# One VectorE instruction per head for bias, negation and maximum of the first attention's scores; the third group's copies on VectorE

## The chip, the cores and the metric

The kernel runs on one core of one Trainium2 chip. The metric is the time of one execution in microseconds (us) on the device, as the median of several runs; smaller is better. In the rows below the engines are PE (TensorE, matrix products), PEld (its weight loads), DVE (VectorE), ACT (ScalarE), POOL (GpSimd) and SP (SyncE, which issues the transfers).

## What is computed

Four layers run one after the other on an input of 4 sequences, 256 tokens and 512 features, all in 32-bit floats: attention 0, a gated feed-forward layer, attention 1 and a linear layer, each with a residual and a layer norm behind it. Only attention 0 is touched. It has 32 query heads of 16 features and one shared key and value head, and adds a slope times a distance to each score:

```python
b, s, h = hidden_states.shape                      # 4, 256, 512
q = (hidden_states @ Wq).reshape(b, s, NUM_HEADS, HEAD_DIM)   # 32 heads of 16
kv = hidden_states @ Wkv
k, v = (kv[..., :HEAD_DIM], kv[..., HEAD_DIM:])
scores = jnp.einsum('bqhd,bkd->bhqk', q, k) * scale
bias = slopes[:, None, None] * (pos[None, None, :] - pos[None, :, None])
scores = jnp.where(causal[None, None], scores + bias[None], -jnp.inf)
attn = jax.nn.softmax(scores, axis=-1)
out = jnp.einsum('bhqk,bkd->bqhd', attn, v).reshape(b, s, h)
return out @ Wo
...
x = _layernorm(x + _L0_attn_ref(x, ...), axis=-1)
```

## The kernel before

Each engine has its own program of instructions in order, and the engines wait for one another by semaphores that count up. Attention 0 is the first block of the program (the first 238 us of the span); the next block starts when it is done.

Work is staged by sequence b (0 to 3) and, inside a sequence, by chunk of four heads (c = 0 to 7; `NC0` is 8, `QH` is 4). On each engine a function `work(b, steps, before, more)` writes out the eight steps; sequences 1 and 2 run as two rounds of a hardware loop (`Fori`), on VectorE too. `g` counts chunks over all sequences. The tokens are split into two halves of 128 queries: group 1 (the later queries, four heads by 256 keys, buffers `ps_s1`, `sc1`, `p1`) and group 0 (the earlier queries, which see 128 keys only, `ps_s0`, `sc0`, `p0`). A chunk passes through the engines like this:

- PE writes the scores to PSUM, `scores1` (two banks, two heads each, L725, L727) and `scores0` (one bank, L734, L735), one step ahead of the rest. There is one PSUM buffer for each, so PE waits until VectorE has read the scores before.
- VectorE, in step c: adds the bias (`bias`, masked where causal) to all four heads of group 1 (L592) and group 0 (L595), writing to SBUF; takes the negated maximum of group 1 (L601); takes the reciprocal of the sums of the chunk before (L607); takes the negated maximum of group 0 (L610).
- ScalarE: `exp(score - max)` head by head, with the sum (L477): four heads of group 1, then four of group 0.
- GpSimd: multiplies by the reciprocals (L438).
- PE: transposes the result in three groups (`transposed`, n = 0, 1, 2; L763), two steps behind, into two PSUM banks. The three groups are copied to SBUF: the first two by ScalarE (L502). The third (`pt_k0[..., 0, :]`) is copied by ScalarE between the two halves of its exponentials when c is even (L512), and by VectorE when c is odd (L614).
- PE: multiplies by the values (`outputs`, L776, L779), three steps behind, as the first work of its step; it waits for all three copies. Every second step VectorE takes the low part of the result (L619), which the next `outputs` waits for.

Around this, at fixed steps, lie the next sequence's projections. On VectorE: `q_low` of the second half at the end of step 0 (L550), the copy of the values at the end of step 1 (L623), `v_copies` in step 2, the residual in step 5, `x_low` at the end of step 5 (L542), the layer norm of the sequence before at the end of step 6 (L250 to L270), `q_low` at the head of step 7 and `k_low` at its end (L556). PE starts the first scores of the next sequence when `k_low` is done. In the first sequence VectorE also splits the output weights in step 2 (L536).

The counts that PE waits for are written as functions (`act_copies`, `dve_copies`). The functions that the diff touches:

Of the kernel before, what the change touches and what calls it, by code (L numbers as in the profile page):

```python
# [23 lines left out]
ACT = mybir.ActivationFunctionType  # L24
ALU = mybir.AluOpType
AX = mybir.AxisListType.X

P = 128
S, B, D = 4, 256, 512
NT = S * B // P  # L30
KC = D // P
# [6 lines left out]
QH = 4  # L38
NC0 = H0 // QH
# [253 lines left out]
def attention0(nc, sh, hidden, wq, wkv, wo, ffn, ln_w, latent, dec_w, dec_b):  # L293
# [4 lines left out]
    with ExitStack() as ctx:  # L298
        sb = lambda n, s, d=F32: ctx.enter_context(nc.sbuf_tensor("a0_" + n, s, d))
        ps = lambda n, s: ctx.enter_context(nc.psum_tensor("a0_" + n, s, F32))  # L300
        sem = lambda n: ctx.enter_context(nc.semaphore("a0_" + n))
# [9 lines left out]
        bias = sb("bias", [P, H0, B])  # L311
# [7 lines left out]
        sc1, sc0 = sb("sc1", [P, 2, QH, B]), sb("sc0", [P, 2, QH, P])  # L319
        nmax1, nmax0 = sb("nmax1", [P, 2, QH]), sb("nmax0", [P, 2, QH])  # L320
# [11 lines left out]
        ps_t = ps("ps_t", [P, 2, 512])  # L332
# [10 lines left out]
        k_ps, kb_hi, kb_lo, v_ps, v_sb = sem("k_ps"), sem("kb_hi"), sem("kb_lo"), sem("v_ps"), sem("v_sb")  # L343
        vt_ps, vt_sb = sem("vt_ps"), sem("vt_sb")
        s1_ps, s0_ps = sem("s1_ps"), sem("s0_ps")
        s1_sb, s0_sb = sem("s1_sb"), sem("s0_sb")
        max1, max0 = sem("max1"), sem("max0")
        exp1, exp0 = sem("exp1"), sem("exp0")
        rinv_sb, norm1, norm0 = sem("rinv_sb"), sem("norm1"), sem("norm0")
# [15 lines left out]

        def act_copies(b, c):

            return 5 * KC * b + 5 * (c // 2) + 3 * (c % 2)

        def dve_copies(b, c):  # L370
            return KC * b + c // 2

        def q_bank(k):

# [76 lines left out]
        def _(act):  # L451
# [20 lines left out]
            def exponentials(g, c, t, p, s, nmax, ready, done, reused):  # L472
                if reused:
                    act.wait_ge(pt_ps, 3 * g - 3 - t)
                act.wait_ge(ready, g + 1)
                for j in range(QH):
                    last = nc.scalar.activation(p[:, c % 2, j, :], s[:, c % 2, j, :], ACT.Exp,  # L477
                                                bias=nmax[:, c % 2, j:j + 1], accum_out=rsum[:, c % 2, t, j:j + 1])
                last.then_inc(done, 1)

# [6 lines left out]
            def work(b, steps, before, more):  # L487
                for c in steps:
                    g = NC0 * b + c
                    lagging = c < NC0 + 2 and (before or c >= 2)  # L490
                    if more and c == NC0 - 1:
                        q_high(b + 1, 0)
                    if not before and c == 1:
                        act.wait_ge(wo_in, 16)
                        nc.scalar.activation(wo2[0][:], wo_raw[:], ACT.Copy).then_inc(w_hi, 1)
                    if (before or c >= 4) and c % 2 == 0:
                        act.wait_ge(pv_ps, KC * b + c // 2 - 1)
                        nc.scalar.activation(ot2[0][:, (c // 2 - 2) % KC, :], ps_o[:, 0:B], ACT.Copy).then_inc(ot_hi, 1)
                    if lagging:
                        for n, dst in enumerate((pt_k0[:, c % 2, :, 1, :], pt_k1[:, c % 2, :, :])):  # L500
                            act.wait_ge(pt_ps, 3 * g - 6 + n + 1)
                            nc.scalar.activation(dst, ps_t[:, (c + n) % 2, :].rearrange("p (j n) -> p j n", j=QH),  # L502
                                                 ACT.Copy).then_inc(pt_act, 1)
                    if more and c == 5:
                        x_high(b + 1)
                    if more and c == NC0 - 1:
                        k_high(b + 1)
                    if c < NC0:
                        exponentials(g, c, 1, p1, sc1, nmax1, max1, exp1, before or c >= 2)
                    if lagging and c % 2 == 0:  # L510
                        act.wait_ge(pt_ps, 3 * g - 6 + 3)
                        nc.scalar.activation(pt_k0[:, c % 2, :, 0, :],  # L512
                                             ps_t[:, c % 2, :].rearrange("p (j n) -> p j n", j=QH), ACT.Copy).then_inc(pt_act, 1)
                    if c < NC0:
                        exponentials(g, c, 0, p0, sc0, nmax0, max0, exp0, before or c >= 2)
                    if more and c == NC0 - 1:
                        q_high(b + 1, 1)
# [13 lines left out]
        def _(dve):  # L531
# [39 lines left out]
            def residual(b):  # L571
                for t in range(2):
                    dve.wait_ge(wo_ps, 2 * b + t + 1)
                    out = tile(b, t) if isinstance(b, int) and b == S - 1 else res[:, t, :]
                    nc.vector.tensor_tensor(out, ps_y[:, t, :], tile(b, t), ALU.add).then_inc(res_sb, 1)

            def norm(b):
                dve.wait_ge(res_sb, 2 * b + 2)
                layer_norm_looped(nc, own, lambda: dve.wait_ge(rstd_sb, b + 1), tmp, [res[:, t, :] for t in range(2)],
                                  [tile(b, t) for t in range(2)], var_sb)  # L580

            def work(b, steps, before, more):
                for c in steps:
# [1 line left out]
                    if more and c == NC0 - 1:  # L585
                        q_low(b + 1, 0)
                    if c < NC0:
                        heads = slice(QH * c, QH * c + QH)
                        dve.wait_ge(s1_ps, g + 1)
                        if before or c >= 2:  # L590
                            dve.wait_ge(exp0, g - 1)
                        nc.vector.tensor_tensor(sc1[:, c % 2, :, :], ps_s1[:].rearrange("p k (j n) -> p (k j) n", j=2),  # L592
                                                bias[:, heads, :], ALU.add).then_inc(s1_sb, 1)
                        dve.wait_ge(s0_ps, g + 1)
                        nc.vector.tensor_tensor(sc0[:, c % 2, :, :], ps_s0[:].rearrange("p (j n) -> p j n", j=QH),  # L595
                                                bias[:, heads, P:B], ALU.add).then_inc(s0_sb, 1)
                    if before and c == 5:
                        residual(b - 1)
                    if c < NC0:
                        dve.wait_ge(s1_sb, g + 1)  # L600
                        nc.vector.tensor_reduce(nmax1[:, c % 2, :], sc1[:, c % 2, :, :], op=ALU.max, axis=AX,  # L601
                                                negate=True).then_inc(max1, 1)
                    if c <= NC0 and (before or c >= 1):
                        dve.wait_ge(exp0, g)
                        if before or c >= 3:
                            dve.wait_ge(norm0, g - 2)
                        nc.vector.reciprocal(rinv[:, (c - 1) % 2, :, :], rsum[:, (c - 1) % 2, :, :]).then_inc(rinv_sb, 1)  # L607
                    if c < NC0:
                        dve.wait_ge(s0_sb, g + 1)
                        nc.vector.tensor_reduce(nmax0[:, c % 2, :], sc0[:, c % 2, :, :], op=ALU.max, axis=AX,  # L610
                                                negate=True).then_inc(max0, 1)
                    if c < NC0 + 2 and (before or c >= 2) and c % 2 == 1:
                        dve.wait_ge(pt_ps, 3 * g - 6 + 3)
                        nc.vector.tensor_copy(pt_k0[:, c % 2, :, 0, :],  # L614
                                              ps_t[:, c % 2, :].rearrange("p (j n) -> p j n", j=QH)).then_inc(pt_dve, 1)
# [44 lines left out]
            own.settle()  # L660
            dve.wait_ge(x_in, 16)
            work(0, STEPS, False, True)
            with dve.Fori(1, S - 1) as b:
                own.enter(b - 1, 10)
                work(b, STEPS, True, True)
                own.leave(S - 2)
            work(S - 1, STEPS, True, False)
            work(S - 1, TAIL, True, False)
            residual(S - 1)
# [2 lines left out]
        def _(pe):  # L672
# [46 lines left out]

            def scores1(g, c):  # L720

                if not (isinstance(g, int) and g == 0):
                    pe.wait_ge(s1_sb, g)
                for j2 in range(2):
                    nc.tensor.matmul(ps_s1[:, j2, :], q2[:, c, P:2 * P], kb2[0][:, 2 * j2:2 * j2 + 2, :],  # L725
                                     start=True, stop=False)
                    last = nc.tensor.matmul(ps_s1[:, j2, :], q2[:, c, P:2 * P], kb2[1][:, 2 * j2:2 * j2 + 2, :],  # L727
                                            start=False, stop=True)
                last.then_inc(s1_ps, 1)

            def scores0(g, c):
                if not (isinstance(g, int) and g == 0):
                    pe.wait_ge(s0_sb, g)
                nc.tensor.matmul(ps_s0[:], q2[:, c, 0:P], kb2[0][:, :, 0:P], start=True, stop=False)  # L734
                nc.tensor.matmul(ps_s0[:], q2[:, c, 0:P], kb2[1][:, :, 0:P], start=False, stop=True).then_inc(s0_ps, 1)  # L735

# [6 lines left out]
            def transposed(b, c, n):  # L743
# [9 lines left out]
                if n == 2:  # L753
                    pe.wait_ge(pt_act, act_copies(b, c) + 1)
                elif n == 0 and not first:
                    pe.wait_ge(pt_act, act_copies(b, c) - c % 2)
                elif not first and c % 2 == 1:
                    pe.wait_ge(pt_act, act_copies(b, c))
                elif not first:
                    pe.wait_ge(pt_dve, dve_copies(b, c))  # L760
# [5 lines left out]
            def outputs(b, c):  # L766

                e = c % 2
                pe.wait_ge(pt_act, act_copies(b, c + 1))
                if e == 1:  # L770
                    pe.wait_ge(pt_dve, dve_copies(b, c + 1))
                elif not (isinstance(b, int) and b == 0 and c == 0):
                    pe.wait_ge(ot_lo, KC * b + c // 2)
                rows = [ps_o[2 * DH0 * j:2 * DH0 * j + 2 * DH0, :] for j in range(QH)]
                for j in range(QH):
# [1162 lines left out]
```

## Time and profile before

| | |
|---|---|
| median of 3 runs | 930.73 us (930.19 to 930.79) |
| profiled execution, its own time | 928.88 us |
| its span | 927.1 us |
| PE, DVE, ACT busy over the span | 91%, 77%, 48% |
| attention 0 | about 0 to 238 us of the span |

The span is what the profiler saw from the first to the last instruction; the execution's own time is longer by what lies around it. Shares over the whole span mix four layers; attention 0 has to be read from its own stretch. A row of the timeline gives the start, the duration, the engine, the line, the operation and the tiles; two rows of one engine can overlap a little, so the distance from one start to the next (the pitch) is what an instruction takes from its engine, and the duration is a little longer. In brackets stands the idle time ahead of it and what ended it.

### The profile page before, as it was taken

Reading aid. Unit: us, or ns where it says so; the run is one execution under the profiler, and the core shown is the slowest. Engines: PE = TensorE matmul, PEld = TensorE weight load, DVE = VectorE, ACT = ScalarE, POOL = GpSimd, SP = SyncE. Lnnn points to the kernel's source line nnn. Section 1 sums busy time; section 2 is a strip of 40 time slices with the busy share of each in tenths; the row PEclk is TensorE's granted clock in tenths of the full one; section 3 lists DMA queues with packets and bytes.
Section 4 is the critical chain, followed back from the end, with each engine's and each line's share of the span. In section 5 each row is a group of like instructions: output and inputs, shape, how many; then the busy total and the mean of one; then the engine's idle time right before and its main releaser. Section 6 shows DMA issues by size and latency. Waiting matters only on the chain.

```text
span 927.1 us, 13686 instructions
## 1 busy us (share of the span) xinstructions
PE 847.0 (91%) x4816; PEld 701.9 (76%) x4816; DVE 712.9 (77%) x991; ACT 447.9 (48%) x1108; POOL 392.3 (42%) x275
## 2 busy tenths in 40 slices
PE   5689989897899999999989999999979988999987
PEld 4467767674688888888877888888868776888866
DVE  5878888886675545655469988888898999899875
ACT  3698989896433335333445233333433422334314
POOL 1344544455030000000128666665576656666534
PEclk9899999998999999999999999999999998999999
DMA  8000000000133223432313232223213331331102
GB/s 287 24 23 2 24 1 0 0 2 1 58 102 101 89 85 115 138 119 84 109 68 114 82 140 91 101 110 113 99 61 114 114 114 69 117 116 50 48 1 91
DMA packets 19872, 73.60 MB, mean 79 GB/s; under 512 B 3825, under 2 KB 3825, under 8 KB 15857
## 3 DMA queue, kind: packets, MB, share of 16 engines
q1 hardware_dynamic: 19824, 72.99, 22.4%
q8 instruction: 28, 0.46, 0.2%
q14 instruction: 20, 0.16, 0.1%
HBM read 70.88 MB, written 2.10 MB: 79 GB/s over the span
## 4 chain that ended last, share of the span: by engine, by line
PE 32%; DVE 11%; issue 3%; POOL 2%; ACT 1%; DMA 1%; DVEq 0%; POOLq 0%; SPq 0%; ACTq 0%
PE banks L281 10%; PE banks L282 10%; PE banks L283 10%; DVE a_sc L1542 2%; DVE early L1535 2%; PE banks L1798 2%; DVE a_o L1600 1%; POOL a_wp1l L1312 1%; DVE a_o L1642 1%; DVE early L1600 1%; DVE a_wsum L1594 1%; DVE a_o L1645 1%; DMA a_p_raw<-wproj 1%; DVE a_otl L1546 1%; POOL a_wq0l L177 0%
## 5 line engine op out<-in xcount | busy, mean ns | idle before, releaser
L438 POOL TENSOR_TENSOR a_p<-a_p,a_rinv 128x1024 f32<-128x1024 f32 x64 | 94.6, 1499 | 124.2 <-DVE a_rinv L607 124.2
L177 POOL TENSOR_TENSOR a_wq0l<-a_q_raw,a_wq0h 128x768 fp32r<-128x768 f32 x32 | 62.8, 1977 | 140.2 <-ACT a_wq0h L149 140.2
L477 ACT ACTIVATE a_p<-a_sc,a_nmax 128x256 f32<-128x256 f32 (+1 forms) x256 | 112.9, 448 | 14.9 <-DVE a_nmax L601 13.9
L1063 DVE SCALAR_TENSOR_TENSOR f_gated<-f_th,banks 128x512 f32<-128x512 f32 x28 | 19.2, 687 | 91.3 <-ACT f_th L973 91.3
L177 POOL TENSOR_TENSOR a_wq1l<-a_q_raw,a_wq1h 128x768 fp32r<-128x768 f32 x32 | 63.2, 1989 | 53.7 <-ACT a_wq1h L149 53.7
L1535 DVE TENSOR_TENSOR early<-banks,early 128x1536 f32<-128x1536 f32 (+2 forms) x48 | 58.6, 1220 | 19.1 <-PE banks L283 17.1
L973 ACT ACTIVATE f_th<-banks 128x512 f32<-128x512 f32 x28 | 16.7, 598 | 111.3 <-PE banks L283 111.3
L929 POOL TENSOR_TENSOR f_ln_rstd<-f_ln_ve,mhalf 128x2 f32<-128x2 f32 x4 | 2.8, 697 | 143.7 <-DVE f_ln_ve L215 143.7
L763 PE MATMUL a_ps_t<-ident,a_p 128*128 128x128 f32 x384 | 56.5, 285 | 3.7 <-ACT a_pt_k L502 3.7
L1392 ACT ACTIVATE a_oth<-banks 128x512 fp32r<-128x512 f32 x48 | 28.8, 600 | 63.5 <-PE banks L1798 63.5
L1542 DVE TENSOR_REDUCE a_sc<-early 128x12 f32<-128x1536 f32 (+2 forms) x48 | 58.2, 1212 | 0.6
L763 PEld LDWEIGHTS a_ps_t<-ident,a_p 128*128 128x128 f32 x384 | 44.5, 145 | 15.8 <-issue 10.1
L1312 POOL TENSOR_TENSOR a_wp1l<-a_p_raw,a_wp1h 128x512 fp32r<-128x512 f32 x32 | 45.5, 1457 | 12.1 <-ACT a_wp1h L1388 12.1
L477 ACT ACTIVATION_READ_ACCUMULATOR a_p<-a_sc,a_nmax 128x1 f32 x256 | 49.5, 193 | 0.0
L1798 PE MATMUL banks<-ident,a_o 128*128 128x128 f32 x192 | 30.2, 281 | 19.3 <-DVE a_otl L1546 13.8
L1450 ACT ACTIVATE early<-banks 128x512 f32<-128x512 f32 x16 | 9.6, 597 | 73.0 <-PE banks L283 73.0
L281 PE MATMUL banks<-a_wq0h,a_xh 128*128 128x512 f32 x108 | 44.5, 412 | 0.0
L281 PE MATMUL banks<-f_nh,f_gu0h 128*128 128x512 f32 x112 | 43.8, 391 | 0.4 <-DVE f_nl L1028 0.3
L592 DVE TENSOR_TENSOR a_sc<-a_ps_s,a_bias 128x1024 f32<-128x1024 f32 x32 | 39.0, 1219 | 6.1 <-PE a_ps_s L727 5.6
L283 PE MATMUL banks<-f_nh,f_gu0l 128*128 128x512 f32 x112 | 43.6, 389 | 0.0
L282 PE MATMUL banks<-f_nl,f_gu0h 128*128 128x512 f32 x112 | 43.6, 389 | 0.0
L281 PE MATMUL banks<-f_nh,f_gu1h 128*128 128x512 f32 x112 | 43.6, 389 | 0.0
(327 smaller groups left out, 2893.9 us busy)
## 6 DMA issues: line engine op xcount, KB each, us to landing
a_q_raw<-wqkv SPq DMA_DIRECT2D x15, 1536.0 KB, 6.2
a_p_raw<-wproj SPq DMA_DIRECT2D x16, 1024.0 KB, 4.9
gu_raw<-ffn SPq DMA_DIRECT2D x28, 512.0 KB, 4.1
early<-ffn SPq DMA_DIRECT2D x28, 256.0 KB, 2.6
a_xs<-hidden SPq DMA_DIRECT2D x4, 512.0 KB, 3.3
x<-hidden SPq DMA_DIRECT2D x1, 2048.0 KB, 13.9
out<-x SPq DMA_DIRECT2D x8, 256.0 KB, 2.0
a_q_raw<-wqkv SPq DMA_DIRECT2D x4, 384.0 KB, 3.4
```

The source lines that it names most:

```text
L177: self.nc.gpsimd.tensor_tensor(self.wq2[e][1][:, kc, :], self.q_raw[:, kc, :], self.wq2[e][0][:, kc, :].bitcast(F32), ALU.subtract).then_i ...
L281: nc.tensor.matmul(out, a[0], b[0], start=first, stop=False, skip_group_check=True)
L282: nc.tensor.matmul(out, a[0], b[1], start=False, stop=False, skip_group_check=True)
L283: return nc.tensor.matmul(out, a[1], b[0], start=False, stop=last, skip_group_check=True)
L438: nc.gpsimd.tensor_tensor(p[:, c % 2, :, :], p[:, c % 2, :, :], spread(rinv[:, c % 2, t, :], 2, p.shape[-1]), ALU.mult).then_inc(done, 1)
L477: last = nc.scalar.activation(p[:, c % 2, j, :], s[:, c % 2, j, :], ACT.Exp, bias=nmax[:, c % 2, j:j + 1], accum_out=rsum[:, c % 2, t, j:j ...
L592: nc.vector.tensor_tensor(sc1[:, c % 2, :, :], ps_s1[:].rearrange("p k (j n) -> p (k j) n", j=2), bias[:, heads, :], ALU.add).then_inc(s1_ ...
L763: last = nc.tensor.transpose(ps_t[:, (c + n) % 2, P * j:P * j + P], src, sh.ident[:])
L1312: nc.gpsimd.tensor_tensor(wp2[e][1][:, j, :], raw, wp2[e][0][:, j, :].bitcast(F32), ALU.subtract).then_inc(wp_lo, 1)
L1535: nc.vector.tensor_tensor(prod[:, 0:s, :, :], spread(ps_p[:, Q_BANK[s], :].rearrange("p (j d) -> p j d", j=QG), 1, s), spread(kv[:, e, 0:s ...
L1542: nc.vector.tensor_reduce(sc[:, s - 1, 1:s + 1, :], prod[:, 0:s, :, :], op=ALU.add, axis=AX).then_inc(sc_sb, 1)
L1798: last = nc.tensor.transpose(t_bank(n, s)[:, P * j:P * j + P], o[:, s - 1, j, :], sh.ident[:])
```

## The change

Bias, negation and maximum become one instruction for each head and group, `tensor_tensor_reduce`: it writes `-(score + bias)` to SBUF and the smallest of these values, which is the negated maximum, to `nmax`. ScalarE's exponential takes its input times -1 in return, and waits head by head. The separate adds and reductions (four instructions in each step) go; eight come. PE's `scores1` waits for the first two heads ahead of its first bank and for the others ahead of the second; `scores0` waits for all four heads of group 0. Group 0's instructions now stand behind the reciprocal, and the third group's copy is done by VectorE in every step, behind them. On VectorE the loop over sequences 1 and 2 is written out.

```diff
         def act_copies(b, c):
-            return 5 * KC * b + 5 * (c // 2) + 3 * (c % 2)
+            return 2 * (NC0 * b + c)
         def dve_copies(b, c):
-            return KC * b + c // 2
+            return NC0 * b + c
...
             def exponentials(g, c, t, p, s, nmax, ready, done, reused):
-                act.wait_ge(ready, g + 1)
                 for j in range(QH):
-                    last = nc.scalar.activation(p[:, c % 2, j, :], s[:, c % 2, j, :], ACT.Exp,
+                    act.wait_ge(ready, QH * g + j + 1)
+                    last = nc.scalar.activation(p[:, c % 2, j, :], s[:, c % 2, j, :], ACT.Exp, scale=-1.0,
                                                 bias=nmax[:, c % 2, j:j + 1], accum_out=rsum[:, c % 2, t, j:j + 1])
...
-                    if lagging and c % 2 == 0:
-                        act.wait_ge(pt_ps, 3 * g - 6 + 3)
-                        nc.scalar.activation(pt_k0[:, c % 2, :, 0, :],
-                                             ps_t[:, c % 2, :].rearrange("p (j n) -> p j n", j=QH), ACT.Copy).then_inc(pt_act, 1)
...
+            def negated(out, scores, slopes, least):
+                return nc.vector.tensor_tensor_reduce(out, scores, slopes, -1.0, 3.0e38, ALU.add, ALU.min, least)
...
-                        nc.vector.tensor_tensor(sc1[:, c % 2, :, :], ps_s1[:].rearrange("p k (j n) -> p (k j) n", j=2),
-                                                bias[:, heads, :], ALU.add).then_inc(s1_sb, 1)
-                        dve.wait_ge(s0_ps, g + 1)
-                        nc.vector.tensor_tensor(sc0[:, c % 2, :, :], ps_s0[:].rearrange("p (j n) -> p j n", j=QH),
-                                                bias[:, heads, P:B], ALU.add).then_inc(s0_sb, 1)
+                        for j in range(QH):
+                            negated(sc1[:, c % 2, j, :], ps_s1[:, j // 2, B * (j % 2):B * (j % 2) + B],
+                                    bias[:, QH * c + j, :], nmax1[:, c % 2, j:j + 1]).then_inc(max1, 1)
                     if before and c == 5:
                         residual(b - 1)
-                    if c < NC0:
-                        dve.wait_ge(s1_sb, g + 1)
-                        nc.vector.tensor_reduce(nmax1[:, c % 2, :], sc1[:, c % 2, :, :], op=ALU.max, axis=AX,
-                                                negate=True).then_inc(max1, 1)
...
                     if c < NC0:
-                        dve.wait_ge(s0_sb, g + 1)
-                        nc.vector.tensor_reduce(nmax0[:, c % 2, :], sc0[:, c % 2, :, :], op=ALU.max, axis=AX,
-                                                negate=True).then_inc(max0, 1)
-                    if c < NC0 + 2 and (before or c >= 2) and c % 2 == 1:
+                        dve.wait_ge(s0_ps, g + 1)
+                        for j in range(QH):
+                            negated(sc0[:, c % 2, j, :], ps_s0[:, P * j:P * j + P], bias[:, QH * c + j, P:B],
+                                    nmax0[:, c % 2, j:j + 1]).then_inc(max0, 1)
+                    if c < NC0 + 2 and (before or c >= 2):
                         dve.wait_ge(pt_ps, 3 * g - 6 + 3)
                         nc.vector.tensor_copy(pt_k0[:, c % 2, :, 0, :],
...
-            with dve.Fori(1, S - 1) as b:
-                own.enter(b - 1, 10)
+            for b in range(1, S - 1):
                 work(b, STEPS, True, True)
-                own.leave(S - 2)
...
             def scores1(g, c):
-                if not (isinstance(g, int) and g == 0):
-                    pe.wait_ge(s1_sb, g)
                 for j2 in range(2):
+                    if not (isinstance(g, int) and g == 0):
+                        pe.wait_ge(max1, QH * g - 2 + 2 * j2)
...
             def scores0(g, c):
                 if not (isinstance(g, int) and g == 0):
-                    pe.wait_ge(s0_sb, g)
+                    pe.wait_ge(max0, QH * g)
```

The waits of `transposed` and `outputs` on the copies follow the new owners: `outputs` now waits for VectorE's third copy in every step.

## Rows read from the trace of the kernel before

**Rows 1.** Busy time by engine in one stretch (us, instructions), clock share, transfers.

```profile
140.00:160.00 20.00, 18.98 (x148) 14.44 (x150) 16.66 (x28) 18.33 (x68) 11.47 (x8) 1.00 0.00 0
```

**Rows 2.** Timeline of VectorE, all of step 2 of sequence 2.

```profile
138.28 0.42 DVE L623 COPY a_vt<-a_ps_y 128x256 f32<-128x256 f32 x1 [1.13 <-PE a_ps_y L283]
138.62 1.22 DVE L592 TENSOR_TENSOR a_sc<-a_ps_s,a_bias 128x1024 f32<-128x1024 f32 x1
139.75 0.68 DVE L595 TENSOR_TENSOR a_sc<-a_ps_s,a_bias 128x512 f32<-128x512 f32 x1
140.35 1.21 DVE L601 TENSOR_REDUCE a_nmax<-a_sc 128x4 f32<-128x1024 f32 x1
141.47 0.19 DVE L607 RECIPROCAL a_rinv<-a_rsum 128x8 f32<-128x8 f32 x1
141.58 0.63 DVE L610 TENSOR_REDUCE a_nmax<-a_sc 128x4 f32<-128x512 f32 x1
142.13 0.42 DVE L619 TENSOR_TENSOR a_otl<-a_ps_o,a_oth 128x256 fp32r<-128x256 f32 x1
142.47 0.28 DVE L565 COPY a_v<-a_ps_y 128x32 f32<-128x32 f32 x2
142.66 1.22 DVE L592 TENSOR_TENSOR a_sc<-a_ps_s,a_bias 128x1024 f32<-128x1024 f32 x1
```

**Rows 3.** Groups by line, VectorE, 0 to 230 us (busy, mean ns; idle before).

```profile
L592 DVE TENSOR_TENSOR a_sc<-a_ps_s,a_bias 128x1024 f32<-128x1024 f32 x32 | 39.0, 1219 | 6.1 <-PE a_ps_s L727 5.6
...
L614 DVE COPY a_pt_k<-a_ps_t 128x512 f32<-128x512 f32 x15 | 10.3, 686 | 8.6 <-PE a_ps_t L763 8.6
```

**Rows 4.** Groups by line, ScalarE, 0 to 230 us.

```profile
L477 ACT ACTIVATION_READ_ACCUMULATOR a_p<-a_sc,a_nmax 128x1 f32 x256 | 49.5, 193 | 0.0
...
L512 ACT ACTIVATE a_pt_k<-a_ps_t 128x512 f32<-128x512 f32 x16 | 9.3, 580 | 0.4 <-PE a_ps_t L763 0.4
```

**Rows 5.** Who waited for whom, 0 to 230 us: total us, times, longest.

```profile
ACT a_p L477 <- DVE a_nmax L601: 13.9, 14, 4.4
...
PE a_ps_o L776 <- ACT a_pt_k L512: 10.0, 8, 2.4
```

**Rows 6.** Timeline of PE: starts that matter in sequences 0, 2 and 3.

```profile
54.53 0.64 PE L776 MATMUL a_ps_o<-a_pt_k,a_v 128*32 128x256 f32 x8 [1.74 <-ACT a_pt_k L512]
...
130.44 0.60 PE L763 MATMUL a_ps_t<-ident,a_p 128*128 128x128 f32 x4
...
133.12 0.64 PE L776 MATMUL a_ps_o<-a_pt_k,a_v 128*32 128x256 f32 x8 [0.92 <-ACT a_pt_k L512]
...
136.13 0.48 PE L734 MATMUL a_ps_s<-a_kbh,a_q 128*128 128x512 f32 x1
...
144.21 0.64 PE L776 MATMUL a_ps_o<-a_pt_k,a_v 128*32 128x256 f32 x8 [0.70 <-ACT a_pt_k L512]
...
222.61 1.08 PE L776 MATMUL a_ps_o<-a_pt_k,a_v 128*32 128x256 f32 x8 [4.17 <-DVE a_pt_k L614]
```

**Rows 7.** Timeline of VectorE: starts that matter in sequences 0 and 2.

```profile
52.11 1.21 DVE L592 TENSOR_TENSOR a_sc<-a_ps_s,a_bias 128x1024 f32<-128x1024 f32 x1
...
60.49 1.22 DVE L592 TENSOR_TENSOR a_sc<-a_ps_s,a_bias 128x1024 f32<-128x1024 f32 x1
...
127.53 1.22 DVE L592 TENSOR_TENSOR a_sc<-a_ps_s,a_bias 128x1024 f32<-128x1024 f32 x1 [1.45 <-PE a_ps_s L727]
...
131.50 1.41 DVE L550 TENSOR_TENSOR a_q<-a_ps_y,a_q 64x512 fp32r<-64x512 f32 x2
...
159.13 0.69 DVE L614 COPY a_pt_k<-a_ps_t 128x512 f32<-128x512 f32 x1 [1.46 <-PE a_ps_t L763]
...
169.61 1.41 DVE L550 TENSOR_TENSOR a_q<-a_ps_y,a_q 64x512 fp32r<-64x512 f32 x2
...
175.18 1.65 DVE L556 SCALAR_TENSOR_TENSOR a_kbl<-a_ps_y,a_own_rows,a_kbh 128x256 fp32r<-128x256 f32 x4
...
178.18 1.23 DVE L592 TENSOR_TENSOR a_sc<-a_ps_s,a_bias 128x1024 f32<-128x1024 f32 x1 [1.36 <-PE a_ps_s L727]
```

More of the change, by code:

```diff
@@ L345, in attention0 @@
         s1_ps, s0_ps = sem("s1_ps"), sem("s0_ps")
-        s1_sb, s0_sb = sem("s1_sb"), sem("s0_sb")
         max1, max0 = sem("max1"), sem("max0")
@@ L587, in work @@
                     if c < NC0:
-                        heads = slice(QH * c, QH * c + QH)
                         dve.wait_ge(s1_ps, g + 1)
@@ L755, in transposed @@
                 elif n == 0 and not first:
-                    pe.wait_ge(pt_act, act_copies(b, c) - c % 2)
-                elif not first and c % 2 == 1:
                     pe.wait_ge(pt_act, act_copies(b, c))
@@ L769, in outputs @@
                 pe.wait_ge(pt_act, act_copies(b, c + 1))
-                if e == 1:
-                    pe.wait_ge(pt_dve, dve_copies(b, c + 1))
-                elif not (isinstance(b, int) and b == 0 and c == 0):
+                pe.wait_ge(pt_dve, dve_copies(b, c + 1))
+                if e == 0 and not (isinstance(b, int) and b == 0 and c == 0):
                     pe.wait_ge(ot_lo, KC * b + c // 2)
```

## The prediction, written before the result was known

> **What bounds the kernel now.** I first read the stretches. In attention 0 three engines are nearly full at once: in the 20 us from 140, PE is busy 18.98, ACT 18.33, DVE 16.66, at full clock [rows 1]. So no engine's sum sets the time; the order in which they wait for one another does. The list of waits names the hand-overs: ACT's exponentials wait 13.9 us for the negated maxima, and PE's `outputs` wait 10.0 us for ACT's copy of the third group [rows 5], which stands behind four exponentials. Last I followed the timelines. A whole sequence takes 50.65 us, from 127.53 to 178.18 [rows 7], and the work that sets it runs: first add of step 0, maximum, exponentials, ACT's copy, `outputs` of step 1 at 133.12 after 0.92 idle [rows 6], PE's step 1, the values' copy at 138.28, the adds and maximum of step 2 [rows 2], exponentials, ACT's copy, `outputs` at 144.21 after 0.70 idle [rows 6], then PE without a pause until it releases VectorE's copy at 159.13; from there VectorE alone (step 6, the layer norm, `q_low` at 169.61, step 7, `k_low` at 175.18), and PE's first scores up to 178.18 [rows 7]. The end of attention 0 releases the next block, which has its first weights already, so I pass what is won there on to the end in full.
>
> **The change part by part.** VectorE's four instructions take 1.13 + 0.60 + 1.12 + 0.55 = 3.40 us of a step by their pitch; the reciprocal takes 0.11, the low part 0.34, and the third copy 0.60 like the other 512 elements [rows 2]. 512 more elements cost 0.53, so an element costs 1.04 ns and an instruction 0.07 besides.
>
> The new instruction isn't in this trace. Its main part should be 256 x 1.04 ns + 0.07 = 0.335 us, or 0.20 for 128 elements: 4 x (0.335 + 0.20) = 2.14 us a step. Open is what the minimum costs that it hands out. Below: nothing, if it is written along the way. Above: 193 ns each, the full duration of ACT's reads of its accumulator [rows 4], 8 x 0.193 = 1.54. Between them I take a tiny VectorE instruction: two copies of 32 elements go by in 0.19 [rows 2], 0.095 each, 0.06 without their elements. That is 8 x 0.06 = 0.5, so 2.64 us a step, 0.40 for a head of group 1 and 0.26 for one of group 0; bounds 2.14 and 3.68. VectorE wins 0.76 in each step, and gives 0.60 back in each even step for the copy.
>
> The Trainium skill (VectorE: DVE Perf Modes, section on the TRN2 errata) says that each instruction pays a fixed cost, so that many small ones lose; it gives 120 cycles from PSUM. As an estimate by that page the eight would take 2.60 and the four 3.57 us, a gain of 0.97 instead of 0.76, which would make the total some 3 us better; the pitch here shows a smaller fixed part, 0.07 instead of 0.125, and the row decides.
>
> ACT loses one copy (580 ns by duration) in each of 16 even steps [rows 4]; the exponentials' factor and satisfied waits head by head I cost at nothing, since the exponential ahead of each covers them. Exponentials now start when the first head is ready, one instruction into the step, where they waited for add, add and maximum. Writing out VectorE's loop I cost at nothing: it is issued ahead of work that lasts.
>
> Two orders get worse. `scores1` and `scores0` of the next step were released by the adds; now by the last new instruction on each bank, and group 0's stand behind group 1's and the reciprocal: 1.6 + 0.11 + 1.04 = 2.75 us into the step instead of 1.73. And VectorE's copy waits for PE's third transposes, with `q_low`, `k_low`, the norm and the next step queued behind it.
>
> Walked through one middle sequence with 0.40 and 0.26 (times as in the rows):
>
> - Steps 0 and 1. `outputs` of step 1 no longer waits for ACT: 0.92 idle gone on PE. But VectorE's copy can start only when PE's third transposes of step 0 end (130.44 + 0.60 = 131.04 [rows 6]); copy and low part take it to 131.98, so `q_low` starts 0.48 later than its 131.50 [rows 7], and step 1's first head at 133.42. Group 0 is done at 133.42 + 2.75, and with 0.1 for the signal (my allowance) PE sees it at 136.27, and `scores0`, which ran at 136.13 [rows 6], waits for it: 0.14 later. Everything up to the values' copy and step 2 is 0.14 later. The idle that went comes back as this wait.
> - Step 2. `outputs` loses its 0.70 idle [rows 6]; 0.1 goes to the later `scores0`. Now 0.6 earlier.
> - Steps 3 to 5. PE runs through: 0.6 earlier at VectorE's copy (159.13) [rows 7].
> - Step 6: -0.76 for the eight, +0.60 for the copy ahead of the norm: `q_low` 0.76 earlier. Step 7 has its copy on VectorE already: another -0.76. ACT's `k_high` ends just ahead of this, so `k_low` and the next sequence start 1.5 earlier.
>
> So -1.5 each for sequences 1 and 2: -3.0. If ACT's `k_high` isn't in time, step 7 gives 0.3 less in each.
>
> Sequence 0 has the larger holes: PE's `outputs` of step 5 waits for ACT until 54.53, 1.74 idle [rows 6]. VectorE reaches step 5 at 52.11 now [rows 7]. With 0.76 won in each of five steps, 1.2 given back in two, and PE's transposes in between holding it up, I put that at 51.0. `outputs` can start right there, 3.5 earlier; PE's step, the copy and `x_low` follow as before, and step 6 starts at 57.0 instead of 60.49 [rows 7]. Steps 6 and 7 win 0.76 each, with the copy of step 6 hidden behind the wait for `q_high`: -1.5. Together about -4.9.
>
> Last sequence and tail: `outputs` of the first tail step waits for the copy of step 7 (222.61, 4.17 idle [rows 6]). Step 6 wins little there, as the copy sits in front of the norm; step 7 wins its 0.76; ACT, two copies lighter, frees the last transposes earlier. I take -1.2.
>
> Sum: -4.9 - 3.0 - 1.2 = -9.1 us. On the profiled execution's 928.88 us (1.78 more than its span) this gives 919.8; the median lies 1.85 above that execution, so **930.73 - 9.1 = 921.6 us**.
>
> How it hangs on the price: the eight instructions lie on the path about five times in sequence 0, 3.5 times in each middle sequence and twice in the last, 14 times. At 2.14 us a step the total gains another 0.5 x 14 = 7: 914.6. At 3.68 it loses 1.04 x 14 = 14.6: 936.2. The change breaks even at 2.64 + 9.1 / 14 = 3.29 us a step, when a hand-out costs 0.14 instead of 0.06.
>
> **The rivals.**
>
> - *The hand-out is dear* (slower). Place: eight times in VectorE's step, ahead of PE's `scores0` and ahead of the copy. It decides from 0.14 each; with 0.15 to 0.193 the time is 931 to 936. For it: ACT's read lasts 193 ns [rows 4]. Against it: VectorE's small instructions overlap to 0.06.
> - *Half rate* (slower). A second pass per element would double the elements' part: 1536 x 1.04 ns = 1.6 us a step, 4.24 in all, 1.6 x 14 = 22 us more: 944. Against it: the add of PSUM and SBUF runs at 1.04 ns [rows 2]; no row sums up while it reads two tiles. The Trainium skill (Vector Engine (DVE) Microarchitecture Reference, points that are easy to get wrong) says that a two-source instruction of this family halves its rate when both sources are in SBUF and wider than bf16. Here one source is in PSUM, so by the page's wording it shouldn't.
> - *The wait moves* (little gain). VectorE's copy behind the third transposes holds up `q_low` and the next step, and PE then waits for the eight in steps 1 to 4 as it does in my step 1. The middle sequences and the last then win nothing, sequence 0 some 3: 927 to 928. For it: idle of 8.6 us ahead of VectorE's 15 copies already [rows 3].
> - *Cheap hand-out*: 2.14 us a step, 912 to 916. That the change leaves the sixteen ACT copies where they are, or keeps the adds, is excluded by the code.
>
> **How the numbers follow.** About 0.2% (1.9 us) is what a measurement of this kernel can tell from no change. My forecast, 917 to 926: 0.45. Cheap hand-out: 0.12. The wait moves, 926 to 930: 0.17. Dear hand-out, 930 to 937: 0.17. Half rate: 0.09. Faster: 0.45 + 0.12 + 0.15 = 0.72; same: 0.02 of the moved wait and 0.05 of the dear hand-out, 0.07; slower: 0.12 + 0.09 = 0.21. Range 913 to 935: it leaves out half rate and the ends of the cheap and the dear case. The likeliest case's own range is 917 to 926.
>
> **What the profile after would show.** VectorE's new rows with pitch near 0.40 and 0.26; if a separate row for the minimum stands there, near 0.06 of pitch. No ACT copy of the third group, and no wait of `outputs` for ACT; waits of PE's scores for VectorE instead, in step 1 above all. Sequence 0 about 5 us shorter, the middle ones 1.5 each, and everything from the next block on unchanged in length. Wrong would make it: a pitch over 0.48 for 256 elements; the exponentials, now with a wait each, further apart than before; a pause of VectorE where its loop was written out; PE at half clock for longer, if its pauses in sequence 0 fall differently.

## The result and the profile after

The changed kernel takes **915.93 us** (915.71 to 916.65, four runs) against 930.46 for the kernel before on the same chip: ratio **0.9846, 95% interval 0.9829 to 0.9863**, 14.5 us less. I had forecast 9.1 less, 921.6 us. The time lies outside my likeliest case, 917 to 926, in the corner of my rival "cheap hand-out", 912 to 916, to which I gave 0.12.

The profiled execution's span is 914.0 us, 13.1 less than before. The page after, its first part (busy us, share, instructions):

```profile
span 914.0 us, 14062 instructions
PE 845.6 (93%) x4816; PEld 697.4 (76%) x4816; DVE 685.6 (75%) x1391; ACT 439.0 (48%) x1092; POOL 392.0 (43%) x275
```

Attention 0 after, cut where VectorE begins a sequence's first step: sequence 0, sequences 1 and 2. Columns: length, then busy time of PE, PEld, DVE, ACT, POOL, the granted clock, transfers.

```profile
25.44:69.51 44.07, 36.62 (x283) 27.46 (x282) 32.62 (x157) 40.20 (x150) 20.25 (x14) 1.00 0.07 25
69.51:117.60 48.09, 45.95 (x379) 35.88 (x378) 35.89 (x175) 42.49 (x161) 23.86 (x17) 1.00 0.04 12
117.60:165.67 48.07, 45.97 (x379) 35.91 (x378) 35.89 (x174) 42.45 (x160) 23.85 (x17) 1.00 0.00 1
```

Sequence 2 took 50.65 us before [rows 7] and takes 48.07, 2.58 less; sequence 1 2.67 less, sequence 0 6.94 less. From sequence 3's first step to the next block's first instruction it is 59.34 us against 60.72, and attention 0 begins 0.32 earlier. That is 13.9; the rest of the program is 0.8 longer. PE is now busy 46.0 of 48.1 us in a middle sequence, where it was 45.4 of 50.65: at most some 2 us are left there without less work for PE.

VectorE's timeline after, first step of sequence 2 (start, duration, operation; it answers to [rows 2]):

```profile
117.60 0.42 DVE L574 CUSTOM_DVE_ANT_0 a_sc<-a_ps_s,a_bias 128x256 f32<-128x256 f32 x1 [1.36 <-PE a_ps_s L718]
117.95 0.08 DVE L574 DVE_READ_ACCUMULATOR2_ANT a_nmax<- 128x1 f32 x1
117.95 0.42 DVE L574 CUSTOM_DVE_ANT_0 a_sc<-a_ps_s,a_bias 128x256 f32<-128x256 f32 x1
118.29 0.08 DVE L574 DVE_READ_ACCUMULATOR2_ANT a_nmax<- 128x1 f32 x1
...
118.98 0.20 DVE L599 RECIPROCAL a_rinv<-a_rsum 128x8 f32<-128x8 f32 x1
119.09 0.24 DVE L574 CUSTOM_DVE_ANT_0 a_sc<-a_ps_s,a_bias 128x128 f32<-128x128 f32 x1
...
119.47 0.29 DVE L574 CUSTOM_DVE_ANT_0 a_sc<-a_ps_s,a_bias 128x128 f32<-128x128 f32 x1
119.68 0.28 DVE L574 CUSTOM_DVE_ANT_0 a_sc<-a_ps_s,a_bias 128x128 f32<-128x128 f32 x1
```

The hand-out of the minimum is a row of its own, 82 ns long, but the next head's instruction starts together with it. Four heads of 256 elements go by in 1.38 us (117.60 to 118.98), 0.345 each; those of 128 follow at 0.21, the first at 0.165: **2.18 us a step**, where I had taken 2.64.

Who waited for whom after, 0 to 225 us (total, times, longest; it answers to [rows 3, 5]):

```profile
DVE a_pt_k L607 <- PE a_ps_t L752: 30.6, 28, 3.2
ACT a_p L476 <- DVE a_nmax L574: 5.2, 3, 3.0
PE a_ps_o L764 <- DVE a_pt_k L607: 5.7, 6, 3.6
PE a_ps_s L716 <- DVE a_nmax L574: 5.1, 6, 2.0
```

PE's 10.0 us for ACT's third copy are gone, ACT's 13.9 for the maxima are 5.2, and VectorE's idle ahead of its copies grew from 8.6 (15 copies) to 30.6 (32 copies): it has slack in most steps.

### The profile page after: what moved, and what is told of

Same layout as the page of the kernel before. It is cut to its first block and busy times, and to the rows that moved or that the text cites. A ratio compares the mean times of both kernels' runs of the same rounds, so it can differ in the third digit from the quotient of the medians.

```text
span 914.0 us, 14062 instructions
## 1 busy us (share of the span) xinstructions
PE 845.6 (93%) x4816; PEld 697.4 (76%) x4816; DVE 685.6 (75%) x1391; ACT 439.0 (48%) x1092; POOL 392.0 (43%) x275
## 5 line engine op out<-in xcount | busy, mean ns | idle before, releaser
L437 POOL TENSOR_TENSOR a_p<-a_p,a_rinv 128x1024 f32<-128x1024 f32 x64 | 92.5, 1467 | 108.5 <-DVE a_rinv L599 108.5
L574 DVE CUSTOM_DVE_ANT_0 a_sc<-a_ps_s,a_bias 128x256 f32<-128x256 f32 (+1 forms) x256 | 74.3, 346 | 5.7 <-PE a_ps_s L718 5.5
L607 DVE COPY a_pt_k<-a_ps_t 128x512 f32<-128x512 f32 x32 | 22.1, 691 | 30.6 <-PE a_ps_t L752 30.6
L1786 PEld LDWEIGHTS banks<-ident,a_o 128*128 128x128 f32 x192 | 23.1, 142 | 27.4 <-issue 14.2
L1588 DVE TENSOR_TENSOR early<-early,a_pr 128x1024 f32<-128x1024 f32 (+1 forms) x32 | 43.7, 1405 | 0.0
```

What stands on the lines that cost most here:

```text
L437: nc.gpsimd.tensor_tensor(p[:, c % 2, :, :], p[:, c % 2, :, :], spread(rinv[:, c % 2, t, :], 2, p.shape[-1]), ALU.mult).then_inc(done, 1)
L574: return nc.vector.tensor_tensor_reduce(out, scores, slopes, -1.0, 3.0e38, ALU.add, ALU.min, least)
L1588: return nc.vector.tensor_tensor(out, v, spread(pr[:, s0 - 1:T, t, :], 3, DH1), ALU.mult)
L1786: last = nc.tensor.transpose(t_bank(n, s)[:, P * j:P * j + P], o[:, s - 1, j, :], sh.ident[:])
```

## The experiments

Theory A: VectorE's shorter instructions are the gain. B: ACT, free of sixteen copies, is. Each ratio is to runs of the kernel before on the same chip; the medians of before lie between 929.26 and 930.46 us, so ratios are what compares the experiments with one another.

**1. The fused instruction alone.** The third group's copies as before.

```
+                    if lagging and c % 2 == 0:
+                        act.wait_ge(pt_ps, 3 * g - 6 + 3)
+                        nc.scalar.activation(pt_k0[:, c % 2, :, 0, :],
...
-                    if c < NC0 + 2 and (before or c >= 2):
+                    if c < NC0 + 2 and (before or c >= 2) and c % 2 == 1:
```

> The one-instruction form of bias, negation and maximum as in the changed kernel; the third group's copies stay split as before (ACT in even steps, VectorE in odd ones). Theory A, the price of VectorE's instructions is what moved the time: VectorE keeps its 1.18 us a step and doesn't pay 0.60 in the even steps; 909 to 917 us. Theory B, freeing ACT from the sixteen copies is what moved it: PE's `outputs` wait for ACT again, most of their 10 us comes back, 922 to 927 us.

912.98 us, ratio 0.9829 (0.9815 to 0.9842). A holds: this half alone gives the whole gain. The middle sequences take 47.4 us, 0.7 less than with the copies moved, and from sequence 3's first step to the next block it is 56.95 us instead of 59.34 (run 6 shows why). PE's `outputs` still wait 6.3 us in all for ACT's third copy, where it was 10.0; taking these waits away by moving the copies wins nothing more.

**2. The copies alone.** Two adds and two reductions as before, every third copy on VectorE.

> Adds and reductions as in the kernel before (four instructions a step); all third-group copies on VectorE. Theory A: VectorE pays 0.60 us more in every even step and gains nothing, PE's waits for ACT turn into waits for VectorE; 930 to 936 us. Theory B: the ten microseconds that `outputs` waited for ACT are won, 919 to 924 us.

926.51 us, 0.9978 (0.9967 to 0.9989): some 2 us faster, and both missed. What was freed on PE came back as other waits (before: 6.1 us for the adds, 13.9 on ACT for the maxima). The waits of this kernel, 0 to 235 us:

```profile
PE a_ps_s L721 <- DVE a_sc L588: 10.4, 10, 3.4
ACT a_p L477 <- DVE a_nmax L597: 19.0, 14, 4.1
PE a_ps_o L769 <- DVE a_pt_k L610: 6.7, 6, 4.9
```

The halves don't add: -16 alone, -2 alone, -14.5 together.

**3. What the minimum costs.** The kernel before with its adds cut head by head, reductions kept.

```
-                        nc.vector.tensor_tensor(sc1[:, c % 2, :, :], ps_s1[:].rearrange("p k (j n) -> p (k j) n", j=2),
-                                                bias[:, heads, :], ALU.add).then_inc(s1_sb, 1)
+                        for j in range(QH):
+                            last = nc.vector.tensor_tensor(sc1[:, c % 2, j, :], ps_s1[:, j // 2, B * (j % 2):B * (j % 2) + B],
+                                                           bias[:, QH * c + j, :], ALU.add)
+                        last.then_inc(s1_sb, 1)
```

> The kernel before with its two adds of a step cut head by head into eight, reductions unchanged: what a head's instruction costs without the minimum. Pitch of 256 elements 0.335 us and of 128 elements 0.20 us if the fixed part is 0.07 us as I had worked it out, so that the minimum costs 0.01 in the fused one; 0.28 to 0.30 if the fixed part hides in such a row and the minimum costs 0.05. Time, theory A (14 passages, 6 more instructions of 0.07 a step, 0.42 us): 6 us more than before, about 936.5. Theory C (VectorE's price hardly on the path before either): within 1.5 us of before.

936.24 us, 1.0072 (1.0059 to 1.0086). VectorE's timeline, first step of sequence 2:

```profile
131.06 1.42 DVE L592 TENSOR_TENSOR a_sc<-a_ps_s,a_bias 128x256 f32<-128x256 f32 x4 [1.45 <-PE a_ps_s L730]
132.39 0.88 DVE L597 TENSOR_TENSOR a_sc<-a_ps_s,a_bias 128x128 f32<-128x128 f32 x4
133.18 1.21 DVE L604 TENSOR_REDUCE a_nmax<-a_sc 128x4 f32<-128x1024 f32 x1
```

Four adds of 256 go by in 1.33 us, 0.333 each, four of 128 in 0.79, 0.198 each: the main part was priced rightly at 0.335 and 0.20, and the minimum costs **0.012 us** a head (0.345 and 0.21 with it), not 0.06. The 0.40 us that a step became dearer cost 6.7 us by the ratio, where my 14 passages give 5.6.

**4. My price put back.** First a memset of one column ahead of each head.

```
     def negated(out, scores, slopes, least, spare):
+        nc.vector.memset(spare, 0.0)
```

> The changed kernel with one tiny VectorE instruction (a memset of one column of a spare tile) ahead of each of the eight per-head instructions of a step. My forecast priced the hand-out of the minimum at 0.06 us a head, and the profile after shows about 0.01; this puts a cost of that size back. Theory A with 14 passages through the path: 0.06 to 0.095 us each, 0.5 to 0.75 us a step, 7 to 10 us more: 923 to 926 us. Theory C, VectorE has slack now (it waits 30.6 us for PE's third transposes) and PE is nearly full: less than 3 us more, 916 to 919 us.

916.89 us, 0.9868 (0.9853 to 0.9883), the interval touching that of the changed kernel. It tests little: the memset hides. Timeline of VectorE:

```profile
120.36 0.42 DVE L576 CUSTOM_DVE_ANT_0 a_sc<-a_ps_s,a_bias 128x256 f32<-128x256 f32 x1
120.39 0.06 DVE L575 MEMSET a_pad<- 128x1 f32 x1
120.71 0.08 DVE L576 DVE_READ_ACCUMULATOR2_ANT a_nmax<- 128x1 f32 x1
120.72 0.42 DVE L576 CUSTOM_DVE_ANT_0 a_sc<-a_ps_s,a_bias 128x256 f32<-128x256 f32 x1
```

A head's pitch grows from 0.345 to 0.35 or 0.36 with it. So I took a copy of 16 columns, from the bias tile in SBUF:

```
+        nc.vector.tensor_copy(spare, slopes[:, 0:16])
```

> The changed kernel with a copy of 16 columns to a spare tile ahead of each of the eight per-head instructions of a step, as the memset of one column turned out to cost only 0.01 us. Price from the rows of before: two copies of 32 elements go by in 0.19 us, so 16 elements should cost about 0.07 to 0.08 each, 0.6 us a step. It puts the per-head price that my forecast assumed (0.40 and 0.26 us) back, and a little more. Theory A, 14 passages through the path: 8 us more than the changed kernel, 922 to 925 us. Theory C, PE is the bound in the middle sequences after the change: under 4 us more, 916 to 919.5 us.

985.43 us, 1.0596 (1.0575 to 1.0617), far outside both. Timelines of VectorE and of GpSimd, where it happens:

```profile
136.51 2.89 POOL L438 TENSOR_TENSOR a_p<-a_p,a_rinv 128x1024 f32<-128x1024 f32 x2 [4.19 <-DVE a_rinv L601]
...
136.59 1.84 DVE L575 COPY a_pad<-a_bias 128x16 f32<-128x16 f32 x1
138.35 0.28 DVE L576 CUSTOM_DVE_ANT_0 a_sc<-a_ps_s,a_bias 128x128 f32<-128x128 f32 x1
138.56 0.08 DVE L576 DVE_READ_ACCUMULATOR2_ANT a_nmax<- 128x1 f32 x1
138.56 0.87 DVE L575 COPY a_pad<-a_bias 128x16 f32<-128x16 f32 x1
```

The copy usually takes 0.17; these two end about where GpSimd's two instructions end (1.85 and 1.04 us of the 2.89). The same copy from PSUM tells the two causes apart:

```
+        nc.vector.tensor_copy(spare, scores[:, 0:16])
```

> As the kernel with a 16-column copy ahead of each per-head instruction, but the copy reads the scores in PSUM instead of the biases in SBUF. Theory P, the long copies of that kernel (up to 1.84 us) stood behind GpSimd's instruction because both used SBUF alone: here each costs 0.07 to 0.08 us whatever GpSimd does, 0.6 us a step. Then theory A, 14 passages: 8 to 9 us more than the changed kernel, 923 to 926 us; theory C, only the steps where VectorE alone sets the time pay (steps 6 and 7 of three sequences, half of sequence 0): 4 to 6 us more, 919.5 to 922 us. If P is wrong the copies stay long and the time is near 985 us.

925.25 us, 0.9955 (0.9941 to 0.9969). P holds, the copies stay at 0.16 to 0.17 beside GpSimd's products:

```profile
125.88 2.89 POOL L438 TENSOR_TENSOR a_p<-a_p,a_rinv 128x1024 f32<-128x1024 f32 x2 [3.67 <-DVE a_rinv L601]
...
125.96 0.17 DVE L575 COPY a_pad<-a_ps_s 128x16 f32<-128x16 f32 x1
126.04 0.28 DVE L576 CUSTOM_DVE_ANT_0 a_sc<-a_ps_s,a_bias 128x128 f32<-128x128 f32 x1
```

The step's instructions now take 2.83 us (123.89 to 125.60 and 125.71 to 126.83), 0.65 more, and the time is 9.3 us longer (10.1 by the ratios); 14 passages give 9.1. Theory A's total fits, its distribution doesn't: the middle sequences grow 1.7 each, 2.6 passages instead of 3.5, the last part by 0.9, 1.4 instead of 2, and sequence 0 by 4.3, where the granted clock is 0.93 instead of 1.00; 1.7 of that may be the clock (run 8). Without it about 11 passages are left. So the price of VectorE's instructions does move the time, but the count of 14 isn't confirmed.

**5. Release head by head.** ACT waits once for all four heads of a group.

```
+    act.wait_ge(ready, QH * g + QH)
     for j in range(QH):
-        act.wait_ge(ready, QH * g + j + 1)
```

> The changed kernel, but ACT waits once for all four heads of a group instead of head by head; VectorE's instructions are the same. Theory H, the early start of the exponentials carries a good part of the gain: group 1's first exponential starts 3 x 0.345 = 1.04 us later in each step, some 14 times on the path as I counted VectorE's own instructions: 922 to 930 us. Theory A, VectorE's shorter sum carries it, and ACT is seldom waiting at a step's start (three waits of 5.2 us together in the profile after): less than 3 us, 915 to 918 us.

917.68 us, 0.9867 (0.9852 to 0.9882): theory A's band. The middle sequences are as long as in the changed kernel (48.08); only sequence 0 is longer, 45.75, with its clock at 0.96 instead of 1.00. I can't tell from these runs whether the release gives anything there. PE's own release by bank, with the first scores freed after two heads, is in every kernel here that has the fused instruction and wasn't tried by itself.

**6. Where the moved copies cost.** One copy per sequence, that of step 6, back on ACT.

```
-                    if c < NC0 + 2 and (before or c >= 2):
+                    if c < NC0 + 2 and (before or c >= 2) and c != 6:
```

> The changed kernel with one of the sixteen third-group copies per four put back on ACT: that of step 6, which stands on VectorE ahead of the layer norm and `q_low`. Leaving all of them on ACT gave 913.0 us. Theory D, the copy costs only where VectorE alone sets the time, which is step 6: 0.6 us in each of the three sequences that have a norm there, 913 to 914.5 us. Rival, its cost lies elsewhere (step 0 ahead of `q_low`, the tail): 915 to 916.5 us.

915.88 us, 0.9848 (0.9834 to 0.9862): by time, no difference, which is the rival's range. In the trace step 6 of a middle sequence falls from 9.12 to 8.55 us and the sequence from 48.1 to 47.5, nearly the length without any moved copy (run 1): in the middle sequences the copy costs in step 6 alone, as D says. Theory D left out the end: from sequence 3's first step to the next block it is 56.24 us instead of 59.34, 0.76 less in step 6 and 2.35 less behind it, in step 7 and the tail. There PE's first `outputs` of the tail stands behind a shorter pause, and the granted clock of the stretch is 1.00 instead of 0.83. The changed kernel (PE's timeline, then step 7 and the tail, columns as above):

```profile
208.03 1.08 PE L764 MATMUL a_ps_o<-a_pt_k,a_v 128*32 128x256 f32 x8 [3.64 <-DVE a_pt_k L607]
```

```profile
204.90:225.01 20.11, 14.29 (x97) 10.09 (x97) 11.19 (x39) 6.69 (x23) 6.74 (x5) 0.83 0.00 1
```

And this run:

```profile
207.27 0.64 PE L770 MATMUL a_ps_o<-a_pt_k,a_v 128*32 128x256 f32 x8 [2.29 <-DVE a_pt_k L611]
```

```profile
204.15:221.91 17.76, 12.22 (x100) 8.55 (x101) 11.18 (x39) 7.00 (x25) 6.75 (x5) 1.00 0.01 1
```

Against this stands sequence 0, 1.58 us longer than in the changed kernel, at a clock of 0.96 instead of 1.00. The profiled execution is the shortest of the five (913.99); why the median shows none of the gain stays open.

**7. The layer norm's statistics in step 5**, on top of run 1, where VectorE has time; then also GpSimd's reciprocal root ahead of its products; then this with the changed kernel and step 6's copy on ACT. In the diff `norm` is the statistics alone, ahead of the copy; `power` is GpSimd's root, moved in the second and third kernel.

```
+                    if before and c == 5:
+                        norm(b - 1)
...
-                    if before and c == 5:
+                    if before and c == 4:
                         power(b - 1)
```

> The kernel with the fused instruction only (copies as before, 913.0 us) with the layer norm's statistics moved from step 6 to step 5, ahead of that step's copy, where VectorE waits for PE's third transposes; the scaling stays in step 6. Theory D, VectorE alone sets the time from the copy of step 5 to the next sequence: step 6 loses 2.1 us of statistics and the 0.8 us wait for the reciprocal root, of which PE, busy 46 us of 47.4 in a middle sequence, can pass on some 1.4 each: 908 to 911 us. Rival, something else (ACT's `q_high`, PE itself) holds step 6: 912 to 914 us.

> The kernel with the fused instruction only and the statistics in step 5, and GpSimd's reciprocal root moved ahead of its step-5 products (it ran behind them, so VectorE waited 2.5 us for it in step 6). Theory D: step 6 gets at least 2 us shorter on VectorE; PE's own work, 46 us of a middle sequence, lets 0.6 to 1.2 us of it through in each of three sequences: 909 to 911.5 us. Rival, PE is the bound there already, or `q_low` then waits for ACT and PE: 912.5 to 914.5 us.

> The changed kernel with the copy of step 6 on ACT, the statistics in step 5 and GpSimd's reciprocal root ahead of its step-5 products. Theory D: as for the kernel beside it, 909 to 911.5 us, at most 1 us from it. Rival, PE is the bound already: 912.5 to 916 us.

914.35, 912.85 and 914.43 us; ratios 0.9822 (0.9806 to 0.9839), 0.9813 (0.9800 to 0.9827) and 0.9839 (0.9825 to 0.9852). Theory D missed three times: all three intervals overlap that of run 1. The last two times lie in the rivals' ranges, the first just above its own (912 to 914). The second is the fastest of all kernels here, 0.3% below the changed one, the intervals just apart; most of that lies from sequence 3's first step on (56.4 us instead of 59.3), where the tail runs at a granted clock of 1.00 as in run 6. PE's pauses in sequence 2 of the second kernel (timeline; idle before, releaser):

```profile
122.69 0.64 PE L780 MATMUL a_ps_o<-a_pt_k,a_v 128*32 128x256 f32 x8 [0.65 <-ACT a_pt_k L515]
149.15 0.64 PE L780 MATMUL a_ps_o<-a_pt_k,a_v 128*32 128x256 f32 x8 [0.78 <-DVE a_pt_k L620]
158.22 0.66 PE L767 MATMUL a_ps_t<-ident,a_p 128*128 128x128 f32 x4 [0.25 <-ACT a_pt_k L505]
163.72 0.49 PE L729 MATMUL a_ps_s<-a_kbh,a_q 128*128 128x512 f32 x1 [0.65 <-DVE a_kbl L559]
```

2.3 us of 47.7, where run 1 takes 47.4: two microseconds taken from VectorE in step 6 reach nobody, as its `q_low` then waits 1.67 us for ACT, and the copy behind the statistics is later (PE waits 0.78, in run 1 0.32). So PE's work and ACT's `q_high` both hold the sequence; these runs don't part the two.

**8. VectorE's loop written out**, in the kernel before.

```
-            with dve.Fori(1, S - 1) as b:
-                own.enter(b - 1, 10)
+            for b in range(1, S - 1):
                 work(b, STEPS, True, True)
-                own.leave(S - 2)
```

> The kernel before with nothing changed but VectorE's loop over the two middle sequences, which is written out. My forecast put this at nothing: within 1 us of before. Rival, the written-out code costs or gains at its start or through code loading: over 2 us from before, either way.

929.0 us, 0.9997 (0.9988 to 1.0006): nothing, as forecast. The fused instruction inside the loop wasn't tried.

The same run shows the clock. Its instructions of sequence 0 are those of the kernel before. Sequence 0 of the kernel before, then of this one (columns as above):

```profile
25.76:76.77 51.01, 38.32 (x284) 30.30 (x282) 40.50 (x59) 42.38 (x155) 22.29 (x14) 0.93 0.07 22
```

```profile
25.16:74.49 49.33, 35.43 (x283) 27.82 (x282) 40.50 (x58) 42.03 (x155) 22.31 (x14) 1.00 0.06 23
```

In both PE pauses 3.36 us for VectorE's add in step 1 (until 32.05 and 31.45). In the 2.55 us behind the pause the granted clock is 0.59 in the one, which is mostly the lower level, and 1.00 in the other; the one falls once more after PE's next pause. Sequence 0 differs by 1.7 us. It also begins 0.60 us earlier in the second, so the difference of the two spans (927.1 and 925.4) isn't the clock alone.

## Why the prediction was right and where it wasn't

**The mis-sized term: the hand-out.** Direction and mechanism held; "what the minimum costs that it hands out" was the wrong size. I took a tiny instruction's 0.06 us; it cost 0.012 (run 3), as the reading row starts together with the next head's instruction. The real 2.18 us a step in my own scale, 921.6 - 14 x 0.46, gives 915.2. That this lies so near the measured 915.93 is partly luck: place by place the same scale gives 7.2 for sequence 0, 3.1 for each middle one and 2.1 for the last, and the profile shows 6.9 (5.3 at equal clock), 2.6 or 2.7, and 1.4. I had named the row to look for, "if a separate row for the minimum stands there, near 0.06 of pitch": it stands there, at a fifth of that. The true value lay beside the lower bound, nothing.

**Fixed price of a short instruction.** The 0.07 us worked out from [rows 2] was right (0.333 and 0.198 in run 3). The Trainium skill (VectorE: DVE Perf Modes, TRN2 errata) would have the eight at 2.60 by its fixed cost, an estimate; the trace doesn't agree: 2.18 with the hand-outs.

**Half rate: no.** One pass, 0.345 us for 256 elements. The Trainium skill's rule on two-source instructions (Vector Engine (DVE) Microarchitecture Reference, points that are easy to get wrong) speaks of two sources in SBUF; the trace agrees with my reading of it, as with one in PSUM it shows no halving.

**Steps 0 and 1: the idle came back as a wait, at another place.** I had it at `scores0`, behind group 0's last instruction. It stands at `scores1`: 0.36 us of idle before 124.56, until the second head's minimum is out (124.42 + 0.08 = 124.50); `scores0` runs at 126.17 without a wait. Both steps together take 11.06 us where they took 11.09, and I had 0.14 more. **Steps 2 to 5: held**, 0.80 earlier at VectorE's copy instead of 0.6 (30.80 us into the sequence, was 31.60).

**Step 6: too small.** I had -0.76 + 0.60 for it; it lost 1.0 us up to `q_low`: -1.22 for the eight, +0.60 for the copy, +0.35 for the copy's wait, and -0.72 that I hadn't seen. Before, an addition of 128 x 2 elements in the norm stood behind GpSimd's product; after, it comes when the product has ended. The timelines of GpSimd and VectorE in step 6 of sequence 2, of the kernel before:

```profile
164.07 2.89 POOL L438 TENSOR_TENSOR a_p<-a_p,a_rinv 128x1024 f32<-128x1024 f32 x2 [3.97 <-DVE a_rinv L607]
...
166.10 0.88 DVE L257 TENSOR_TENSOR a_mean<-a_stats 128x2 f32<-128x2 f32 x1
```

And of the changed kernel:

```profile
151.85 2.89 POOL L437 TENSOR_TENSOR a_p<-a_p,a_rinv 128x1024 f32<-128x1024 f32 x2 [3.38 <-DVE a_rinv L599]
...
152.92 0.69 DVE L607 COPY a_pt_k<-a_ps_t 128x512 f32<-128x512 f32 x1 [0.35 <-PE a_ps_t L752]
...
155.17 0.16 DVE L257 TENSOR_TENSOR a_mean<-a_stats 128x2 f32<-128x2 f32 x1
```

With step 6's copy on ACT (runs 1 and 6) the addition takes 0.63 us. So the copy ahead of the norm, 0.95 with its wait, was half paid by a stall that it took the place of. **Step 7: -0.77 for the forecast -0.76**, but otherwise made up: -1.22 for the eight, and `k_low` waits 0.35 for ACT's `k_high`, which I had named as a risk.

**Sequence 0: -4.9 forecast, -6.9 measured**, of which 1.7 is the clock of the profiled execution (run 8). Against the 49.33 us at full clock it is 5.3, at a price that should have given 7.2 by my five passages: my walk there was some 2 us too generous, and the cheap hand-out covered it. **Last sequence: -1.2, measured -1.4**, but otherwise made up: 0.8 is won ahead of step 7, where I had next to nothing, and 0.5 behind, where I had the rest.

**"The wait moves"** came half true: VectorE waits 30.6 us for the third transposes, but while PE works; what queues behind the copy costs in step 6, and in the tail by PE's clock (run 6). **"Passed on in full": nearly**, 13.9 won, 13.1 left. The signs of being wrong stayed away: exponentials of 256 elements follow at 0.49 us with a wait each (120.90 to 121.39), as before (142.10 to 142.59). **Moving the copies** I had costed as a loss that the fused instruction pays for; that is what the traces of runs 1 and 6 show, 0.6 to 0.7 us per middle sequence and 2.4 to 3.1 from sequence 3's first step on.

## What to carry to other kernels

Price a fused instruction by its pitch beside its neighbours, not by the rows it adds: a read-out that runs beside the next instruction is nearly free, and cutting a tile into heads costs 0.07 us each here. When an edit has two halves, price each with the other in place: moving copies off ACT took away a wait of PE that the list put at 10.0 us, and won 2 us by itself and nothing beside the short adds, as other waits came in its place. And ask which small VectorE instruction with all its operands in SBUF meets a GpSimd instruction: behind the copy, the norm's addition took 0.16 us instead of 0.63.

## What the hardware showed that I had not expected

- A VectorE copy of 128 x 16 from SBUF to SBUF lasted up to 1.84 us instead of 0.17, and an addition of 128 x 2 0.88 instead of 0.16, to the end of a GpSimd product; with PSUM as source it stayed at 0.17 (925 against 985 us for the kernel). The Trainium skill (SBUF — State Buffer, "Who interferes with whom") says that such instructions share a port pair with GpSimd, and that the later one blocks until the other ends; the trace agrees. The fused instruction, with one source in PSUM, isn't touched: 0.28 us for 128 elements beside the product (run 4) and without it.
- A memset of one column between two heads cost 0.01 us of pitch, a copy of 16 columns from PSUM 0.08.
- After the same pause of 3.36 us PE's granted clock fell in one execution and not in the other; sequence 0 differs by 1.7 us. In the tail the stretch behind a pause of 3.64 us ran at 0.83, and behind one of 2.29 us at 1.00: 2.35 us (run 6).
